# Inverting the diagonal blocks of a gated delta rule in blocks of 32 rather than 16

**Profile.** The page is one execution under the profiler, slowest core; times in us unless marked ns, Lnnn a source line. Parts: engine busy times, 40 slices in busy tenths (PEclk is TensorE's granted clock), DMA queues, the critical chain, the costliest instruction groups (busy, mean ns, idle before and its releaser), DMA issues. The chain is left out here.

```text
span 1417.8 us, 23478 instructions
## 1 busy us (share of the span) xinstructions
PE 1342.5 (95%) x8226; PEld 1018.7 (72%) x8226; DVE 953.8 (67%) x1824; ACT 622.3 (44%) x1333; POOL 557.1 (39%) x832
## 2 busy tenths in 40 slices
PE   4779999999999999999999999999999999998898
PEld 4447787787777777777777777777777777685565
DVE  5557676867767777777576767777677777565433
ACT  1434463625354554545363635454544545333111
POOL 4153453444435352617154444334362616250400
PEclk9789999989999999999899999999999999999999
DMA  3021101011111111111111111111111111210111
GB/s 121 19 54 25 44 23 43 17 34 39 39 39 39 39 31 46 24 53 24 46 31 24 34 35 40 37 39 38 39 34 44 24 53 24 71 53 0 35 33 52
DMA packets 98172, 54.54 MB, mean 38 GB/s; under 512 B 77388, under 2 KB 86796, under 8 KB 98060
## 3 DMA queue, kind: packets, MB, share of 16 engines
q1 hardware_dynamic: 98060, 53.09, 13.6%
HBM read 44.28 MB, written 8.78 MB: 37 GB/s over the span
## 5 line engine op out<-in xcount | busy, mean ns | idle before, releaser
L419 PE MATMUL bank<-xnT,wt 128*128 128x512 f32 x640 | 311.7, 611 | 5.5 <-DMA wt<-in_wa 4.3
L773 DVE SCALAR_TENSOR_TENSOR taps<-taps,cwt 128x511 f32<-128x511 f32 (+2 forms) x288 | 256.0, 890 | 6.3
L419 PEld LDWEIGHTS bank<-xnT,wt 128*128 128x128 f32 x640 | 113.5, 193 | 99.0 <-issue 86.7
L1026 POOL TENSOR_TENSOR QT<-QT,gr 128x512 f32<-128x512 f32 x48 | 61.0, 1270 | 234.6 <-PE bank L479 153.6
L1059 POOL TENSOR_TENSOR rk<-kx,nhalf 128x4 f32<-128x4 f32 x16 | 23.1, 1445 | 283.4 <-DVE kx L801 283.4
L1042 POOL TENSOR_TENSOR blkt<-blkB,blkU 128x15 f32<-128x15 f32 (+7 forms) x240 | 89.4, 373 | 106.5 <-DMA blkB<-diag 89.0
L1019 POOL TENSOR_TENSOR BP<-PT,gr 128x512 f32<-128x512 f32 x64 | 94.4, 1509 | 63.0 <-DVE gr L808 56.0
L495 PE MATMUL bank<-wot,OT 128*128 128x256 f32 x512 | 116.9, 381 | 0.4 <-DVE OT L908 0.4
L647 ACT ACTIVATE th<-taps 128x512 f32<-128x512 f32 x96 | 60.5, 630 | 114.6 <-DVE taps L773 114.6
L495 PEld LDWEIGHTS bank<-wot,OT 128*128 128x128 f32 x512 | 94.9, 190 | 12.4 <-DVE OT L908 0.6
L638 ACT COPY taps<-bank 128x512 f32<-128x512 f32 x96 | 56.1, 584 | 107.0 <-PE bank L419 81.1
(11 more groups left out here) (194 smaller groups left out, 2863.5 us busy)
## 6 DMA issues: line engine op xcount, KB each, us to landing
wt<-in_wa SPq DMA_DIRECT2D x33, 512.0 KB, 3.6
wot<-in_wo SPq DMA_DIRECT2D x16, 512.0 KB, 4.5
wt<-in_wa SPq DMA_DIRECT2D x17, 256.0 KB, 2.6
tri_d<-blkO SPq DMA_DIRECT2D x16, 256.0 KB, 2.0
U<-tri_d SPq DMA_DIRECT2D x128, 32.0 KB, 1.9
QT<-in_x SPq DMA_DIRECT2D x4, 512.0 KB, 5.7
diag<-BP SPq DMA_DIRECT2D x128, 16.0 KB, 1.7
blkB<-diag SPq DMA_DIRECT2D x16, 128.0 KB, 2.0
```

Source lines behind the costliest of these rows:

```text
L419: mm = pe.matmul(bank(name)[:, :], wt[:, t if t < 6 else t - 4, kk, :], xnT[:, kk, bass.ds((n // NG) * SEQ, SEQ)], start=(kk == 0), stop=( ...
L773: dve.scalar_tensor_tensor(a[:, d:SEQ], b[:, 0:SEQ - d], cwt[:, t, 3 - d:4 - d], a[:, d:SEQ], ALU.mult, ALU.add).then_inc(C["conv"].sem, 1)
```

**Timings so far.**

| what | before |
| --- | --- |
| time, median of 3 | 1419.6 us |
| the profiled execution's own time | 1419.61 us |
| its span | 1417.8 us |
| PE, matmuls | 1342.5 us busy, 95% of the span |
| PE, weight loads | 1018.7 us busy, 72% |
| DVE (VectorE) | 953.8 us busy, 67% |
| ACT (ScalarE) | 622.3 us busy, 44% |
| POOL (GpSimd) | 557.1 us busy, 39% |
| DMA | 38 GB/s in the mean |

**Reference program.**

```python
def step(Sstate, inp):
    q_t, k_t, v_t, a_t, b_t = inp
    Sstate = Sstate * a_t[..., None, None]
    v_pred = jnp.einsum('bhk,bhkv->bhv', k_t, Sstate)
    delta = (v_t - v_pred) * b_t[..., None]
    Sstate = Sstate + jnp.einsum('bhk,bhv->bhkv', k_t, delta)
    o_t = jnp.einsum('bhk,bhkv->bhv', q_t, Sstate)
    return (Sstate, o_t)
...
_, o = jax.lax.scan(step, S0, (tfirst(q), tfirst(k), tfirst(v), tfirst(alpha), tfirst(beta)))
```

**Modification.** The diagonal blocks that GpSimd inverts become 32x32. There are 64 of them, and each one lies in two partitions, one of which holds the even rows of the inverse and the other the odd rows; the identity that the recurrence starts from comes by DMA. An inversion has 31 steps of two instructions in place of 15. The stages La and Lb and what VectorE did for them go, as does the clearing of U. Lc and Ld (32 to 64) use 64 columns of weights in place of 128, from a B whose 32-blocks are permuted within a unit. B is built on VectorE, in two instructions to a chunk, in place of GpSimd. The orders of the stages on all engines are new, and SyncE issues two loads ahead of the store of the inverses rather than behind it.

```diff
 ORDER = dict(
     pe="""
-        P0 Ra3 La0 P1 Lb0 Rb3 P2 Lc0 Rc3 Ld0 SK Le0 TV GR Lf0 E0 La1 Rb0 TK Lb1 E1 E2 Rc0 P3 Lc1 GT E3 Rd0
-        Ld1 P4 OT0 Le1 P5 La2 Lf1 Ra1 OT1 Lb2 OUT0 OUT1 Rb1 Lc2 OT2 OT3 Rc1 Ld2 Rd1 OUT2 OUT3 G0 Le2 G1 La3
-        Lf2 Ra2 SQ0 SQ1 Lb3 Rb2 SQ2 SQ3 QR1 Lc3 QK0 QK1 Ld3 QK2 Rc2 QK3 QR2 G2 Le3 QR3 Rd2 G3 Lf3""".split(),
+        P0 Ra3 P1 Rb3 Rc3 P2 SK TV GR E0 TK E1 E2 Lc0 P3 Ld0 GT E3 Le0 P4 OT0 Lf0 P5 Lc1 OT1 Rb0 Ld1 OUT0
+        Rc0 Le1 OUT1 Rd0 Lf1 OT2 OT3 Ra1 Lc2 OUT2 Rb1 Ld2 OUT3 Rc1 Le2 Rd1 G0 Lf2 G1 Lc3
+        Ra2 SQ0 SQ1 Ld3 Rb2 SQ2 SQ3 QR1 QK0 QK1 Le3 QK2 Rc2 QK3 QR2 Lf3 G2 QR3 Rd2 G3""".split(),
     act="""
-        P0 P1 Rb3 H0 Lc0 H1 SK Rc3 P2 Ro3 Le0 TV Lf0 E0 GS Rb0 TK E1 E2 H2 P3 Lc1 FS0 FS1 E3 P4 Le1 Rc0 H3
-        Ro0 Lf1 FS2 P5 FS3 Rb1 Lc2 H4 H5 Rc1 Le2 Ro1 SQ0 SQ1 G0 G1 Lf2 SQ2 SQ3 Lc3 Rb2 QR1 Rc2 Ro2 QR2 QR3
-        Le3 G2 G3 Lf3""".split(),
+        P0 P1 Rb3 H0 H1 Rc3 SK Ro3 P2 TV E0 GS TK E1 E2 H2 Lc0 P3 FS0 FS1 E3 Le0 P4 Lf0 H3 FS2 P5 Lc1 FS3
+        Rb0 H4 Rc0 Le1 Ro0 H5 Lf1 Lc2 Rb1 Rc1 Le2 Ro1 G0 Lf2 SQ0 SQ1 G1 Lc3 SQ2 SQ3 Rb2 QR1 Le3 Rc2 Ro2 QR2
+        Lf3 QR3 G2 G3""".split(),
     dve="""
-        Lt0 Lt1 Ra3 La0 Ca0 Cb0 Cc0 Lb0 Ca1 Cb1 Cc1 H0 H1 Ld0 Lt2 Lt3 SK Ca2 Cb2 Cc2 La1 Rs3 FN Lb1 GT Rd0
-        Ld1 H2 Ca3 Cb3 Cc3 OT0 La2 H3 OT1 Ra1 Rs0 Lb2 OUT0 OUT1 Ca4 OT2 Cb4 Cc4 OT3 Ca5 Cb5 Cc5 Ld2 H4 OUT2
-        Rd1 H5 Rs1 OUT3 La3 G0 Ra2 Lb3 G1 SQ3 CL QK0 QK1 Ld3 QK2 QK3 Rd2 Rs2 G2 G3""".split(),
+        Ra3 Ca0 Cb0 Cc0 Ca1 Cb1 Cc1 H0 H1 SK Ca2 Cb2 Cc2 Rs3 FN Lt H2 GT BB0 BB1 BB2 Ld0 BB3 Ca3 Cb3 Cc3 OT0 H3 OT1 Ld1
+        OUT0 OUT1 Rd0 Ca4 Cb4 Cc4 OT2 OT3 Ra1 Rs0 Ca5 Cb5 Cc5 H4 OUT2 Ld2 OUT3 Rd1 H5 Rs1 G0 G1
+        Ra2 SQ3 Ld3 QK0 QK1 QK2 QK3 G2 Rd2 Rs2 G3""".split(),
     pool="""
-        SK Rk0 Rk1 FN E0 E1 E2 E3 Rk2 IV0 IV1 IV2 QR1 QR2 QR3""".split())
-BACK = ("FN", "CL", "FS", "OT", "OUT")
+        SK Rk0 Rk1 FN Rk2 IV0 IV1 IV2 QR1 QR2 QR3""".split())
+BACK = ("FN", "FS", "OT", "OUT")
...
-                def la(n, p, c):
-                    wait(pe, C["t16"], n, c + 1)
+                def unit(t, c, h):
+                    return t[:, 256 * c + 64 * h:256 * c + 64 * h + 64]
+
+                def lc(n, p, c):
+                    wait(pe, C["tt"], n, 2)
                     wait(pe, C["xe64"], n, c)
                     for h in range(HG):
-                        mm = pe.matmul(pair(bX, h, 0), heads(BP[p], c)[:, h, :], half(T, c, 0, 16)[h], start=True, stop=True)
-                    mm.then_inc(C["x16"].sem, 1)
-
-                def lb_(n, p, c):
-                    wait(pe, C["xm"], n, c + 1)
+                        mm = pe.matmul(bX[0:64, 64 * h:64 * h + 64], heads(BP[p], c)[:, h, 64:128], unit(T32, c, h), start=True, stop=True)
+                    mm.then_inc(C["x32"].sem, 1)
+
+                def ld(n, p, c):
+                    wait(pe, C["xe32"], n, c + 1)
                     wait(pe, C["uf"], n, c)
...
                     for h in range(HG):
-                        mm = pe.matmul(pair(bZ, h, 0), heads(Xf)[:, h, :], half(U[p], c, 1, 16)[h], start=True, stop=True)
-                    mm.then_inc(C["z16"].sem, 1)
-
-                def lc(n, p, c):
-                    wait(pe, C["t32"], n, c + 1)
-                    for h in range(HG):
-                        mm = pe.matmul(pair(bX, h, 0), heads(BP[p], c)[:, h, :], half(T, c, 0, 32)[h], start=True, stop=True)
-                    mm.then_inc(C["x32"].sem, 1)
-
-                def ld(n, p, c):
-                    wait(pe, C["xe32"], n, c + 1)
-                    for h in range(HG):
-                        mm = pe.matmul(pair(bZ, h, 0), heads(X32)[:, h, :], half(U[p], c, 1, 32)[h], start=True, stop=True)
+                        mm = pe.matmul(bZ[0:64, 64 * h:64 * h + 64], X32[:, 64 * h:64 * h + 64], half(U[p], c, 1, 32)[h], start=True, stop=True)
                     mm.then_inc(C["z32"].sem, 1)
                 def le(n, p, c):
                     wait(pe, C["u64"], n, c + 1)
+                    wait(pe, C["tt"], n, 4)
                     for h in range(HG):
-                        mm = pe.matmul(bX[64:128, 64 * h:64 * h + 64], heads(BP[p], c)[:, h, 64:128], heads(T, c)[:, h, 0:64],
-                                       start=True, stop=True)
+                        mm = pe.matmul(bX[64:128, 64 * h:64 * h + 64], heads(BP[p], c)[:, h, 32:96], unit(T64, c, h), start=True, stop=True)
                     mm.then_inc(C["x64"].sem, 1)
...
-                    act.mul(halves(X32, 0, 0, 32), bX[:, 0:256].rearrange("p (g u) -> p g u", u=32), -1.0).then_inc(C["xe32"].sem, 1)
+                    x = bX[0:64, 0:256].rearrange("p (h m u) -> p h m u", h=HG, m=2)
+                    y = X32[:, :].rearrange("p (h m u) -> p h m u", h=HG, m=2)
+                    act.mul(y[32:64, :, 0, :], x[32:64, :, 0, :], -1.0)
+                    act.mul(y[96:128, :, 1, :], x[0:32, :, 1, :], -1.0).then_inc(C["xe32"].sem, 1)
...
+                def build_b(n, p, c):
+                    wait(dve, C["e"], n, c + 1)
+                    wait(dve, C["gr"], n, 1)
+                    wait(dve, C["x64"], n - 2, 4)
+                    def blocks(t):
+                        return t.rearrange("p h (b t) -> p h b t", b=4)
+                    b, pt = blocks(heads(BP[p], c)), blocks(heads(PT[p], c))
+                    g = blocks(gr[:, c * P:(c + 1) * P].unsqueeze(1).to_broadcast([P, HG, P]))
+                    dve.tensor_tensor(b[:, :, 0:4:3, :], pt[:, :, 0:2, :], g[:, :, 0:2, :], ALU.mult)
+                    dve.tensor_tensor(b[:, :, 1:3, :], pt[:, :, 2:4, :], g[:, :, 2:4, :], ALU.mult).then_inc(C["bp"].sem, 1)
+
+                def lt(n, p, _):
+                    wait(dve, C["ur"], n, 8)
+                    wait(dve, C["x32"], n - 1, 4)
+                    u = U[p][:, :].rearrange("p (u t) -> p u t", t=P)
+                    t32, t64 = (t[:, :].rearrange("p (u t) -> p u t", t=64) for t in (T32, T64))
+                    dve.transpose(t32[0:32, :, 0:32], u[0:32, :, 0:32]).then_inc(C["tt"].sem, 1)
+                    dve.transpose(t32[64:96, :, 32:64], u[64:96, :, 64:96]).then_inc(C["tt"].sem, 1)
+                    wait(dve, C["x64"], n - 1, 4)
+                    dve.transpose(t64[0:32, :, 0:32], u[0:32, :, 0:32]).then_inc(C["tt"].sem, 1)
+                    dve.transpose(t64[32:64, :, 32:64], u[32:64, :, 32:64]).then_inc(C["tt"].sem, 1)
+
+                def ld(n, p, c):
+                    wait(dve, C["z32"], n, c + 1)
...
                     u = heads(U[p], c)
-                    z = bZ[:, 0:256].rearrange("p (h m u) -> p h m u", h=HG, m=2)
+                    z = bZ[0:64, 0:256].rearrange("p (h m u) -> p h m u", h=HG, m=2)
+                    t64 = T64[:, 256 * c:256 * c + 256].rearrange("p (h t) -> p h t", h=HG)
                     dve.tensor_copy(u[0:32, :, 32:64], z[0:32, :, 0, :])
-                    dve.transpose(heads(T, c)[32:64, :, 0:32], z[0:32, :, 0, :])
-                    dve.tensor_copy(u[64:96, :, 96:128], z[64:96, :, 1, :]).then_inc(C["u64"].sem, 1)
+                    dve.transpose(t64[32:64, :, 0:32], z[0:32, :, 0, :])
+                    dve.tensor_copy(u[64:96, :, 96:128], z[32:64, :, 1, :]).then_inc(C["u64"].sem, 1)
...
-                def build_b(n, p, c):
-                    wait(pool, C["e"], n, c + 1)
-                    if c == 0:
-                        wait(pool, C["gr"], n, 1)
-                    g = gr[:, c * P:(c + 1) * P].unsqueeze(1).to_broadcast([P, HG, P])
-                    pool.tensor_tensor(heads(BP[p], c), heads(PT[p], c), g, ALU.mult).then_inc(C["bp"].sem, 1)
...
                 def invert_blocks(n, p, j):
                     sub = C["sub"]
-                    eye = cs[:, C_EYE:C_EYE + 256].rearrange("p (r t) -> p r t", r=16)
                     if j == 0:
-                        pool.tensor_copy(blkU[:, :, :], eye).then_inc(sub.sem, 1)
                         wait(pool, C["dgr"], n, 1)
-                        wait(pool, C["tuw"], n - 1, 1)
-                    for s in range(15 - 5 * j, 10 - 5 * j, -1):
-                        w = 16 - s
-
-                        t = blkt[:, 0:s * w].rearrange("p (r t) -> p r t", r=s)
-                        col = blkB[:, 0:s, s:s + 1].to_broadcast([P, s, w])
-                        row = blkU[:, s:s + 1, s:16].to_broadcast([P, s, w])
-                        wait(pool, sub, n, 1 + 2 * (w - 1))
+                        wait(pool, C["eye"], n, 1)
+                    for s in range(*((0, 11), (11, 21), (21, STEPS))[j]):
+                        r, w = s // 2 + 1, STEPS - s
+
+                        t = blkt[:, 0:r * w].rearrange("p (r t) -> p r t", r=r)
+                        col = blkU[:, 0:r, s:s + 1].to_broadcast([P, r, w])
+                        row = blkB[:, s:s + 1, s + 1:32].to_broadcast([P, r, w])
+                        wait(pool, sub, n, 2 * s)
                         pool.tensor_tensor(t, col, row, ALU.mult).then_inc(sub.sem, 1)
```

(126 more changed lines are left out.)

1 line of the change is left out of this document (removed).

**After the run.** Run time went up by 13.0%.

The changed kernel takes 1607.2 us (median of 4, 1604.98 to 1608.44), the kernel before 1421.9 us in the same runs. The ratio is 1.130, with a 95% interval of 1.127 to 1.133: 185 us slower.

What follows compares the result with a forecast made beforehand. The prediction took a loop through GpSimd's inversion, about 70 us a body, as the bound; gains of about 75 us over 15 bodies and 7 in the last, less 15 in the first, led it to 1345 us, range 1280 to 1395.

Steps and rivals of the forecast that it cites:

- with the waits around them gone, TensorE alone would need about 65 us a body: TensorE's work in a body: eight stages removed and eight shortened leave about 65 us, and the kernel about 1265 us.
- about 33 us after P0: Start of GpSimd's inversion in a body: behind Rk2, which waits for Rd0, by stage starts summed in the new order.
- a loop through GpSimd: From P0 through inversion, QR1 and QR2 to the next P0: 33 + 31 + 5, about 70 us a body.
- The inversion was put at 31 us: GpSimd's new inversion of 62 instructions, with 0.08 us gaps and eight delays of 0.4 us: 31 us, against 13.7 before.
- The first body was to lose 15 us: First body, where nothing hides the longer inversion: some 15 us lost.
- The strongest way to the other side: VectorE's delays grow with GpSimd's time: inversion 38 us, loop 77 us, kernel 1460 us; any slower outcome had chance 0.09.
- A stage was to take 0.93 us: TensorE's doubling stages with 128 weight columns: 0.93 us each; eight shortened by some 0.3 us, another 2.5 us a body.
- the eight that go: The eight doubling stages a body that the change removes from TensorE: about 7 us saved.
- the terms given: Whole kernel: about 75 us gained over 15 bodies, some 7 in the last, less some 15 in the first.
- a gain of 7 us: The last body, at the kernel's end: some 7 us gained.

**Why the prediction was wrong.**

The forecast was 1345 us, faster; the change made the kernel slower, 1607 us against 1422.

**The main cause: in the new stage lists short pieces of work on which TensorE waits stand behind long waits.** VectorE's copy after Ld0 stands behind GT (the scaled gram matrix) and the building of B; ScalarE's pieces of Le1 and Lf1 stand behind the tanh stages H4 and H5, which wait over 8 us each for taps of VectorE. TensorE stood still for 3.78, 4.92 and 2.75 us a body at these places, and after each of them its granted clock was down to 0.50 for some microseconds. With Ld0's copy put ahead of GT in VectorE's list, and in ScalarE's list H4 put behind Lf1 and H5 behind Lc2 and Rb1, the kernel took 1430.9 us: 176 of the 185 us lost came back. ScalarE's list alone gave 140 us, VectorE's alone 74; why the two together give less than their sum was not taken apart. What was left was one more wait of the kind, 2.06 us before Ld1, whose input ScalarE had behind another tanh stage: with that piece moved ahead as well the kernel took 1398.3 us, 1.75% less than before the change, with the inversion and all matmuls of the change unaltered.

**The account of a body.** Before: TensorE was occupied for 73.73 us and idle for 1.06. After: 73.91 occupied and 14.24 idle, 88.15 in all:

```profile
714.97:789.76 74.79, 73.73 (x479) 56.95 (x479) 54.97 (x103) 37.01 (x81) 31.92 (x48) 1.00 0.14 37
811.64:899.79 88.15, 73.91 (x414) 50.72 (x414) 47.34 (x96) 37.86 (x85) 37.50 (x73) 0.90 0.14 40
```

These are the busy times of the two bodies: the stretch and its length, then PE, PEld, DVE, ACT and POOL with their counts, the granted clock, the DMA share and GB/s. The stages La to Ld took 13.76 us before; Lc and Ld take 4.94 us in the kernel with all these pieces moved, so the change does save 8.8 us. In a body there TensorE is occupied for 67.57 us at a granted clock of 1.00; the 73.91 of the changed kernel, with the same matmuls in the same order, hold 6.3 us for the half clock. What is left, 67.57 - (73.73 - 8.82) = 2.66 us, is other stages taking longer in their new neighbourhood. Together: 13.2 more idle, 6.3 of clock, 2.7 of other stages, less 8.8 saved, makes the 13.4 us by which this body grew.

**The step that failed** is "with the waits around them gone, TensorE alone would need about 65 us a body", and with it the start of the inversion "about 33 us after P0 (starts of the stages summed in the new order)", P0 being the projection that opens a body. Both take TensorE's new list back to back, and so take for granted that in each of the other lists everything is ready in time. The waits of the new lists were so put at nothing; they came to 14.24 us a body, with 6.3 us of half clock behind them. The idle time of the old body, 1.06 us, was the result of lists that fitted together, not a property of TensorE. In the changed kernel Rd0 ended about 42 us after P0 began, with all pieces moved about 37 us. The diff shows what to look for: H4 needs taps that VectorE's list puts after Rd0, ScalarE's list puts H4 before Le1, and TensorE's list puts Lf1, which needs Le1, right after Rd0. On TensorE nothing after Rd0 could go on before VectorE's taps (2.7 us) and then H4, Rc0 and Le1 on ScalarE had passed.

**The bound that was named was not the bound.** The forecast said that a loop through GpSimd, closed by the inversion, would hold a body at 70 us. With most of the inversion's arithmetic left out, so that it took 21.8 us and not 30, the mean body went from 74.8 to 74.0 us with two lists mended, and from 72.55 to 72.1 us with Lc1, the piece before Ld1, moved as well: TensorE with its waits on VectorE and ScalarE holds it, though the loop is close behind, since in those two kernels with the whole inversion GpSimd's QR1 follows it at once. In the changed kernel as it was, GpSimd even stood idle for 4.34 us after the inversion.

**What was right.** The inversion was put at 31 us and took 30.3, with its small instructions lengthened eight times by 0.3 to 0.5 us, as was foreseen, while VectorE ran instructions with two inputs in SBUF. The Trainium skill ("SBUF — State Buffer", two separate sides) describes a lock on a port pair that GpSimd shares with such instructions; the trace agrees: in the body read, all eight longer ones stand beside such instructions of VectorE, as the 0.72 us for 120 elements at 855.04 us beside taps from 854.70 us on, against 0.41 us at 864.46 us. The first body was to lose 15 us, and TensorE waited 13.5 us there. The strongest way to the other side was put in the inversion, at 1460 us: the right sign, by a mechanism that the runs do not bear out.

**Two sums that were a little off.** A stage was to take 0.93 us and, with 64 columns, some 0.3 us less. Most full-width ones took 0.84 us, Lc and Ld among them, and 0.61 us with 64 columns, so the eight narrowed stages save 1.8 us a body and not 2.5; the eight that go save 7.0, as forecast. And the terms given (75 us in 15 bodies, 7 in the last, less 15 in the first) add up to 67 us, which makes 1353 us and not 1345. Neither matters beside a loss of 185 us.

**What stays open.** With all pieces moved the change gains 1.75%, about 2.2 us in a usual body and not the 9 that the matmuls save. The 5.0 us of idle time that its body still has stand in the trace (1.37 us for the scaling of the gram matrix, 1.13 and 0.85 us for copies of ScalarE, 0.95 us for VectorE's gating, smaller ones), and the 2.7 us by which other stages grew; neither was tried. In the changed kernel the end, from GpSimd's last norm of k on, is 20 us longer as well (270.1 us against 249.7), where the forecast counted on a gain of 7 us. Its trace shows two waits of TensorE there that the kernel before does not have: 7.04 us for the last group's inverses, whose store SyncE issued 16.3 us after the inversion had ended, behind the loads that the change puts ahead of it (before the change the store followed at once), and 6.65 us before the last group's Le0, because VectorE's copy after Ld0 stood behind a reduction of feed-forward weights that waited 5.50 us for a DMA. Both are of the kind of the main cause, and both are still there with all pieces moved (5.36 and 8.41 us); no run moved them.

**What to carry to other kernels.**

When a change rewrites the order in which several engines run in step, the sum of one engine's work says only what the body may come to; go through each in-order list and ask for every item that the critical engine waits for, what stands ahead of it there and what that waits for in turn. A short copy behind a long wait can cost much of that wait (here 4.92 us of TensorE's time behind one of 8.72 us on ScalarE), and on TensorE the wait cost once more, in microseconds at half the clock. And when a change that saves work comes out slower, look at the list of the critical engine's waits first: here four stages moved in two lists turned 13% slower into 1.75% faster.

**What the runs showed of the hardware.**

- The granted clock fell behind the shorter waits too: in the kernel with both lists mended TensorE waited 2.06 us before Ld1, the stretch of 4 us in which the wait ended had a granted clock of 0.63, and the output stage behind it took 3.17 us to the next start (737.75 to 740.92 us) where the following one took 1.83. With Lc1 on ScalarE moved as well the wait was gone and the clock was 1.00 over the whole body.
- The half clock took 6.3 us of a body of 88.15 us, nearly half as much as the idle time itself.
- A projection with a stage of 64 weight columns on either side of it takes 1.91 us to the next start (835.50 to 837.41 us in the kernel with both lists mended), with one on one side 1.82 us (802.65 to 804.47 us); before the change one between two full-width stages took 1.77 us (780.97 to 782.74 us). Narrow stages give back a little of what they save.
